# Spreading the routing gate of a fused attention and expert kernel over earlier slots, and its scatters and last routing step with it

### What does this kernel compute?

```python
x = x + _L0_xattn_ref(_layernorm(x, axis=-1), ctx_2048, ctx_2048, Wq, Wk, Wv, Wfc, bfc)
# _L0_ffn_ref(_layernorm(x)):
logits = jnp.einsum('th,eh->te', x, gate_w)
scores = jax.nn.softmax(logits, axis=-1)
topk_w, topk_idx = lax.top_k(scores, TOP_K)             # TOP_K = 2 of 8
topk_w = topk_w / (topk_w.sum(-1, keepdims=True) + 1e-20)
# for every expert e: acc + cw[:, e] * (silu(g) * u @ w2[e]), with g, u = split(x @ w1[e])
shared = silu(x @ sw1.T) * (x @ sw2.T) @ sw3.T
x = x + moe + shared
```

### What does the change do?

Six of the twelve pairs of gate tiles move from slots 20 to 31 into slots 9 to 18, where they share `project_ps` with the projections, so the projection's products wait for ScalarE's copy of the pair, and the pair waits for VectorE's last reading of the products. The other six stay in slots 20 to 28. The transposes of the values move behind the logits. The three groups are ranked in slots 20, 25 and 32 instead of 28, 32 and 35. The scatters start in slot 21 instead of 29 and, three to a slot, end with slot 33 instead of 35: 39 scatters instead of 21 are issued in the attention phase. In the expert phase VectorE makes the second choice of the last group right behind the first, and TensorE ranks that group two items earlier.

```diff
-LOGIT_SLOTS = [GATE_SLOT + GROUP_PAIRS * (g + 1) for g in range(SORT_GROUPS - 1)]
-RANK_SLOTS = [LOGIT_SLOTS[0] + 4, LOGIT_SLOTS[1] + 4, LOGIT_SLOTS[2] + 3]
+PAIR_SLOTS = [9, 10, 13, 14, 17, 18, 20, 21, 22, 24, 26, 28]
+LOGIT_SLOTS = [PAIR_SLOTS[GROUP_PAIRS * (g + 1) - 1] + 1 for g in range(SORT_GROUPS - 1)]
+RANK_SLOTS = [max(slot + 3, GATE_SLOT) for slot in LOGIT_SLOTS]
 SCATTER_SLOT, SCATTERS = RANK_SLOTS[0] + 1, 3
-SCATTERED = SCATTERS * (TILES + 4 - SCATTER_SLOT)
+SCATTER_END = TILES + 2
+SCATTERED = SCATTERS * (SCATTER_END - SCATTER_SLOT)
...
-                if k == GATE_SLOT - 4:
+                if k == PAIR_SLOTS[0] - 3:
                     for src, dst in keep.prefetch:
...
                 if k == SCATTER_SLOT - 1:
-                    pool.wait_ge(xn_ready, SCRATCH_TILE + 1)
+                    pool.wait_ge(kv_done, CHUNKS)
+                    pool.wait_ge(q_done, HALVES * CHUNKS)
...
-                if SCATTER_SLOT <= k < TILES + 4:
+                if SCATTER_SLOT <= k < SCATTER_END:
...
+            def wait_for_pair(slot):
+
+                if slot in PAIR_SLOTS:
+                    pe.wait_ge(gate_xt_ready, PAIR_SLOTS.index(slot) + 1)
+
             def queries(c, m):
...
                 elif m == 1:
                     pe.wait_ge(q_rest_ready, HALVES * c + 1)
+                    wait_for_pair(CHUNK_TILES * (c - LEAD) + 1)
...
             def keys_values(c):
...
                     pe.wait_ge(q_rest_ready, HALVES * (c + 1))
+                    wait_for_pair(CHUNK_TILES * (c - LEAD) + 2)
...
             def transpose_v(c):
...
                     pe.wait_ge(k_rest_ready, c + 1)
+                    slot = CHUNK_TILES * (c - LEAD) + 2
+                    if slot in PAIR_SLOTS:
+                        pe.wait_ge(logits_ready, PAIR_SLOTS.index(slot) + 1)
...
             def gate_transposes(j):
+                slot = PAIR_SLOTS[j]
                 pe.wait_ge(xn_ready, 2 * j + 2)
-                if j == 0:
+                if j >= 1:
+                    pe.wait_ge(logits_ready, j)
+                c, part = chunk_of(slot)
+                if c is not None:
+                    pe.wait_ge(q_rest_ready, HALVES * c + part)
+                elif slot == GATE_SLOT:
                     pe.wait_ge(k_rest_ready, CHUNKS)
                     pe.wait_ge(v_ready, CHUNKS)
-                else:
-                    pe.wait_ge(logits_ready, j)
-                for g, rank_slot in enumerate(RANK_SLOTS):
-                    if rank_slot == GATE_SLOT + j:
-                        pe.wait_ge(keep.placed, g + 1)
+                if slot in RANK_SLOTS:
+                    pe.wait_ge(keep.placed, RANK_SLOTS.index(slot) + 1)
...
             def gate_logits(j):
...
                 pe.wait_ge(gate_xt_ready, j + 1)
+                c, part = chunk_of(PAIR_SLOTS[j] + 1)
+                if c is not None and part == 2:
+                    pe.wait_ge(q_rest_ready, HALVES * (c + 1))
+                if c is not None and part == 3:
+                    pe.wait_ge(k_rest_ready, c + 1)
+                    pe.wait_ge(v_t_ready, c + 1)
...
             def rank(k):
-                if GATE_SLOT + 1 <= k <= GATE_SLOT + GATED_PAIRS:
-                    pe.wait_ge(logits_ready, k - GATE_SLOT)
+                if k - 1 in PAIR_SLOTS:
+                    pe.wait_ge(logits_ready, PAIR_SLOTS.index(k - 1) + 1)
+                if k == GATE_SLOT:
+                    pe.wait_ge(k_rest_ready, CHUNKS)
+                    pe.wait_ge(v_ready, CHUNKS)
...
-                    if j == 3:
-                        transpose_v(c)
-                if GATE_SLOT + 1 <= k <= GATE_SLOT + GATED_PAIRS:
-                    gate_logits(k - GATE_SLOT - 1)
+                if k - 1 in PAIR_SLOTS:
+                    gate_logits(PAIR_SLOTS.index(k - 1))
                 if b_on:
                     shifted(k - 2, 2)
                     values(k - 2, 0)
+                if c is not None and j == 3:
+                    transpose_v(c)
...
-                if GATE_SLOT <= k < GATE_SLOT + GATED_PAIRS:
-                    gate_transposes(k - GATE_SLOT)
+                if k in PAIR_SLOTS:
+                    gate_transposes(PAIR_SLOTS.index(k))
...
-                if GATE_SLOT + 1 <= k <= GATE_SLOT + GATED_PAIRS:
-                    copy_gate_xt(k - GATE_SLOT - 1)
+                if k - 1 in PAIR_SLOTS:
+                    copy_gate_xt(PAIR_SLOTS.index(k - 1))
...
-        RANK_ITEM = GROUP_TILES + 5
+        RANK_ITEM = GROUP_TILES + 3
...
                 if k == GROUP_TILES + 1:
                     sorter.softmax(dve, last_group)
                     sorter.first_choice(dve, last_group)
-                if k == GROUP_TILES + 2:
                     sorter.second_choice(dve, last_group)
```

More of the change, by code:

```diff
@@ L908, in _ @@
                     exponentials(k - 2, (2,))
-                if GATE_SLOT + 1 <= k <= GATE_SLOT + GATED_PAIRS:
-                    copy_logits(k - GATE_SLOT - 1)
+                if k - 1 in PAIR_SLOTS:
+                    copy_logits(PAIR_SLOTS.index(k - 1))
                 if c_on:
@@ L1058, in _ @@
                     take_mean(k - 4)
-                if k == GATE_SLOT:
+                if k == LOGIT_SLOTS[0]:
                     dve.wait_ge(keep.prefetched, 16 * len(keep.prefetch))
```

### What does the profiler show before the change?

How to read it: one execution, slowest core, us unless ns; L and a number is a source line. 1 busy time by engine, 2 the same in 40 slices (tenths; PEclk the granted TensorE clock), 3 DMA queues, 4 the chain that set the end, 5 groups by cost and what they waited for, 6 DMA issues and landing times.

```text
span 588.8 us, 12123 instructions
## 1 busy us (share of the span) xinstructions
PE 518.2 (88%) x3244; PEld 350.8 (60%) x3245; DVE 352.3 (60%) x1108; ACT 289.7 (49%) x701; POOL 236.7 (40%) x319
## 2 busy tenths in 40 slices
PE   2864699999999999998399968999999999999992
PEld 1433256666565777775156745767777777776761
DVE  2335668887776878996424732555555555554387
ACT  3671467777776776677145322333333333333330
POOL 5763133424232211175677660333333333333500
PEclk9886889999999999999789997999999999999996
DMA  8398977847465544121295442333333233332499
GB/s 272 116 210 247 230 231 184 211 120 191 120 174 153 164 116 117 47 68 58 72 315 180 128 135 56 105 104 103 99 104 106 92 108 106 94 106 72 150 398 335
DMA packets 48367, 88.30 MB, mean 150 GB/s; under 512 B 11553, under 2 KB 38433, under 8 KB 46209
## 3 DMA queue, kind: packets, MB, share of 16 engines
q1 hardware_dynamic: 39661, 61.49, 37.6%
q0 software_dynamic: 8656, 26.22, 12.3%
HBM read 55.70 MB, written 33.45 MB: 151 GB/s over the span
## 4 chain that ended last, share of the span: by engine, by line
PE 39%; DVE 3%; issue 3%; POOL 3%; DMA 1%; ACT 1%; SPq 0%; DVEq 0%; ACTq 0%
PE f_up_ps L1310 15%; PE f_y_ps L1335 13%; PE f_up_ps L1313 4%; PE f_xt_ps L1260 3%; POOL sorted_x L184 3%; PE f_at_ps L1322 2%; PE f_at_ps L1323 2%; DVE x_sb L1417 2%; DVE x_sb L1410 1%; DVE f_act L1379 0%; DMA sorted_x<-xn_all,row 0%; DMA f_x_in<-sorted_x 0%; DVE x_sb L1419 0%; ACT f_gated L1353 0%; ACT L100 0%
## 5 line engine op out<-in xcount | busy, mean ns | idle before, releaser
L1235 POOL DMA_INDIRECT token_y<-f_y,f_y_rows x71 | 68.1, 959 | 130.8 <-DVE f_y L1406 128.5
L1310 PE MATMUL f_up_ps<-w_up,f_x_t 128*128 x284 | 98.9, 471 | 0.0
L977 DVE TENSOR_REDUCE row_max<-score_ps 128x8 f32<-128x512 f32 x128 | 84.5, 683 | 7.4 <-PE score_ps L606 6.7
L825 ACT ACTIVATE probs<-shift_ps 128x512 f32<-128x512 f32 x128 | 73.0, 596 | 27.2 <-PE shift_ps L626 26.7
L1360 ACT ACTIVATE f_act_t<-f_at_ps 88x256 f32<-88x256 f32 x103 | 39.0, 379 | 83.3 <-PE f_at_ps L1323 83.3
L1379 DVE TENSOR_TENSOR f_act<-f_up_ps,f_gated 128x176 f32<-128x176 f32 x103 | 35.1, 340 | 72.3 <-ACT f_gated L1353 72.0
L1335 PE MATMUL f_y_ps<-w_down,f_act_t 88*128 x284 | 74.6, 385 | 1.8 <-issue 1.0
L1353 ACT ACTIVATE f_gated<-f_up_ps 128x176 f32<-128x176 f32 x103 | 32.7, 317 | 87.4 <-PE f_up_ps L1310 60.6
L184 POOL DMA_INDIRECT sorted_x<-xn_all,row x64 | 63.1, 985 | 20.8 <-issue 18.9
L1310 PEld LDWEIGHTS f_up_ps<-w_up,f_x_t 128*128 128x128 f32 x284 | 48.7, 191 | 17.0 <-issue 0.7
L606 PE MATMUL score_ps<-k_op,q_op 128*128 128x128 bf16 x512 | 45.3, 223 | 10.1 <-DVE v_all L956 8.0
(11 more groups left out here) (168 smaller groups left out, 899.9 us busy)
## 6 DMA issues: line engine op xcount, KB each, us to landing
q_op<-q_dram SPq DMA_DIRECT2D x48, 256.0 KB
f_x_in<-sorted_x SPq DMA_DIRECT2D x71, 130.0 KB, 2.1
f_chosen<-token_y POOLq DMA_DIRECT2D x8, 1024.0 KB, 14.1
q_dram<-w_shared SPq DMA_DIRECT2D x24, 256.0 KB, 4.2
k_op<-k_dram SPq DMA_DIRECT2D x48, 128.0 KB
x_sb<-in_x SPq DMA_DIRECT2D x8, 512.0 KB, 7.7
xn_all<-in_ctx_t SPq DMA_DIRECT2D x8, 512.0 KB, 5.9
out<-x_sb SPq DMA_DIRECT2D x8, 512.0 KB, 8.2
```

Of the source, the lines that this page charges most:

```text
L825: nc.scalar.activation(probs[:, u], shift_ps[u % 2][:], ACT.Exp).then_inc(probs_ready, 1)
L977: nc.vector.reduce_max(row_max[:, p % 2, 8 * u:8 * u + 8], score_ps[u % 2][:].rearrange("p (n t) -> p n t", t=SEQ), AX.X).then_inc(max_rea ...
L1235: nc.gpsimd.indirect_dma_start(io.token_y, bass.IndirectOffsetOnAxis(ap=y_rows[k % WAYS][:], axis=0), y_sb[k % WAYS][:], None).then_inc(y_ ...
L1310: last = nc.tensor.matmul(up_ps[b][:, 0:2 * INNER], x_t[b][:, h], w_up[:, h, experts[k], :], start=(h == 0), stop=(h == HALVES - 1))
```

### How fast was the old version?

| | |
|---|---|
| time, median of 3 runs | 590.46 us (590.08 to 591.67) |
| time of the profiled execution | 590.68 us |
| its span | 588.8 us |
| TensorE matmul (PE) busy | 518.2 us (88%) |
| VectorE (DVE) busy | 352.3 us (60%) |
| ScalarE (ACT) busy | 289.7 us (49%) |
| GpSimd (POOL) busy | 236.7 us (40%) |

### Did it help?

The kernel now needs 2.3% more time.

| | before | after |
|---|---|---|
| time, median | 590.34 us (4 runs) | 604.80 us (602.95 to 605.65, 4 runs) |
| time and span of the profiled execution | 590.68, 588.8 us | 605.34, 603.5 us |

The ratio is 1.0229, with a 95% interval of 1.0203 to 1.0256: slower by 2.3%, outside the range that was given.

A forecast was written before the change was run, and what follows sets the result against it. TensorE was taken to set the pace throughout attention, with VectorE close behind late. Terms of +9.7, +5, -4.5, -2 and -4.5 summed to +3.7 us, rounded down to 593.0 us, between 585.0 and 600.0 us.

The forecast's parts named there:

- The price of the early pairs: Slots 9 to 18: six pairs bring 9.7 us of TensorE work, plus 5 us waiting for ScalarE's copies, 0.9 a pair.
- What the late slots give back: Late attention slots: 9.7 us leave TensorE, but VectorE has only some 14% idle, so 4.5 us come back.
- The end of attention: Last attention slots: two slots of scatters leave, against a held third scatter of slot 31; net 2 us back.
- the hold: Slot 32: slot 31's third scatter needs group 2's rows, placed in slot 32, and holds GpSimd, then ScalarE; not sized separately.
- The expert phase: TensorE's 6.60 us wait for the last scatters: rows 2.5 us sooner and part of the cold start gone, 4.5 us back.
- slow start: Expert phase, TensorE's cold start: 2.04 us for four products, against 0.87 us later; part of it was to go.

### Why was the prediction wrong?

It forecast 593 us and a slowdown of 0.4%; the kernel took 604.8 us, slower by 2.3%. The direction was right. Its own sum, 3.7 us more, makes 594.2 us; rounding that down took off a further 1.2 us for which it gave no reason. By term:

**Main cause.** Putting six pairs of gate tiles between the projections made the stretch from slot 9 to slot 21 14.9 us longer (99.6 us instead of 84.7), and the late slots gave back 3.6 us (65.8 instead of 69.4). With all pairs in slots 20 to 31 again, and the prefetch, the ranks and the scatters where that puts them, the otherwise changed kernel took 590.94 us, as before.

**The price of the early pairs** was forecast as 9.7 us of work and 5 us of waits, 14.7 in all. That the total held (14.9) is luck, since its parts did not. The 9.7 us are a sum of busy times, which overlap: from start to start a pair takes TensorE 1.30 us and not 1.61, 7.8 us for six. The waits were under-sized: the trace has 6.7 us of them (5.9 for ScalarE's copy, 0.8 for the logits). In the lengths of the slots the six pairs cost 13.8 us. The first ranking, which had no term in this stretch, adds 2.4 us, and the transfers give back 1.2 us in slot 19. The changed kernel with the logits of the six early pairs done twice took 6.8 us more for 5.8 us of work, so nothing set there was free.

**What the late slots give back** was forecast as 4.5 us and measured 3.6. The reason given, that VectorE has no room, was only partly right: with the logits of the six late pairs done twice the changed kernel took 4.8 us more, and five slots of its trace are 0.9 us longer each for 0.96 us of work, so TensorE sets the pace there too. Little came back because a slot loses only 1.1 us with a pair (6.25 us with one, 5.15 without) and because the ranking that moved in makes TensorE wait 1.82 us for VectorE's maxima; its slot takes 8.07 us.

**The end of attention** was the step with the wrong sign: forecast 2 us shorter, measured 3.7 us longer. The forecast saw that a scatter of slot 31 needs rows that are placed in slot 32, and took the hold to be smaller than the gain. The last normalisation did wait less (2.08 us instead of 4.49), but GpSimd stood 8.49 us, ScalarE 6.40, TensorE 5.98, and TensorE then ran at the lower clock of 1.2 GHz, 2.08 us for products that take 1.13. The Trainium skill ("TensorE: Matmul & The Clock Gate", Part 1) says that the clock falls to 1.2 GHz when the engine idles; the trace agrees, with a granted clock of 1.00 before the wait and 0.69 from 298 to 304 us. With one scatter less in slot 31 the stretch was 3.0 us shorter in the trace, and the next tile was held instead, TensorE waiting 3.54 us.

**The transfers were left out.** The seven constants and 910 KB of blank rows moved from slot 16 to slot 6 with the first pair, and the sum had no term for them. Slot 9 grew by 5.4 us in the profiled run: TensorE waited 3.72 us for the small transfers of the maxima behind them, and then ran at a granted clock of 0.71. In the other traces with early pairs slot 9 took 8.8 to 11.6 us instead of 12.4, so this term differs from run to run. Moved alone in the kernel before, the transfers cost 1.4 us by the medians (1.0016 to 1.0067 as a ratio) and 3.1 us in slot 9 of the trace. Both the time to the issue of the maxima and the time from there to their landing grew, by some 2 to 3 us each against the two tiles before; what part is the queue's 3.8 us of issuing and what part the 910 KB was not tried.

**The expert phase** was right in sign, and under-sized: 4.5 us back forecast, 6.1 measured. The wait of 6.60 us at the first sorted tile went altogether, and all of the slow start behind it: 39 scatters were out of the way early, and the last group's rows were ready 3.0 us sooner (2.5 forecast). With only 18 scatters issued in attention the wait was still 4.16 us. What the forecast missed is the price of ranking that group two items earlier: TensorE waits 2.69 us for VectorE's two choices and then runs at a granted clock of 0.52, so that three items take 12.4 us instead of 8.3. The 4.1 us lost there were more than paid for by the wait that went. The slow start itself was priced at 2.04 us against 0.87, which sets a busy time against a distance of starts; the busy time at the full clock is 1.03 us.

So of the 11 us between the forecast sum of +3.7 and the +14.7 measured between the profiled spans, the end of attention is 5.7 us and the transfers are 5.4; the other differences nearly cancel (0.2 early, 0.9 late, 1.6 the other way in the expert phase).

### What carries over to other kernels?

Work that moves into an earlier stage is priced twice: its length there, from start to start and not by busy times, and the wait that it adds where it shares a buffer with that stage, here 1.1 us a pair behind an engine that had other work in turn. Follow everything that must come forward with it, prefetches above all, and ask which small transfers stand behind them. When an engine's in-order queue takes a wait for work of a later slot, price it by all that stands behind it on that engine, and add TensorE's start at the lower clock after it. The same holds for a step that is moved ahead of the work it needs: the ranking put two items earlier bought 3.0 us for the rows and cost TensorE 4.1 us.

### What was not expected of the hardware?

The 910 KB transfer and the constants ahead of it cost TensorE 1.04 us of waiting where they stood before, at 182 us, and 3.72 us where they stand after, at 114 us, though the transfers are the same. A pair whose products are busy for 1.61 us takes 1.30 us from start to start and changes the length of a late slot by 1.1 us only, so a sum of busy times overstates what their removal gives. And a wait of 1.8 us for VectorE's maxima left TensorE at a granted clock of 1.00 in the changed kernel, and was followed by one of 0.51 and 0.59 in the two kernels with logits done twice; in both the slot took 11.2 us instead of 8.1.
